# Preparing the mLSTM pairs' queries and decay rows on GpSimd after the weighting instead of before it, and a mask comparison at another place on VectorE

**Trace summary.** One profiled execution on the slowest core, in us unless ns is written; L12 is line 12 of the kernel. 1 busy time (PEld: TensorE's weight loads), 2 busy tenths in 40 slices (PEclk: granted clock), 3 DMA queues, 4 the chain that ended last, 5 costly groups with the idle time before them and its releaser, 6 DMA issues.

```text
span 1234.0 us, 32393 instructions
## 1 busy us (share of the span) xinstructions
PE 1034.0 (84%) x11974; PEld 823.6 (67%) x11974; DVE 855.0 (69%) x1903; ACT 577.1 (47%) x1119; POOL 222.4 (18%) x243
## 2 busy tenths in 40 slices
PE   5788999969888886899899999899998673698756
PEld 5556888746555656778678877678786552466546
DVE  5565777688999996555677675786775477667455
ACT  1223444556666663343565666465655220344243
POOL 3553222100111101331100000000000122343100
PEclk9997999989999998999999999999999785789778
DMA  9200000000000000000000000000000000000001
GB/s 370 93 2 1 1 0 0 0 1 2 0 0 0 0 0 2 2 1 1 2 2 0 0 0 2 2 1 0 0 0 2 0 0 1 1 1 0 1 0 34
DMA packets 5919, 16.13 MB, mean 13 GB/s; under 512 B 729, under 2 KB 4962, under 8 KB 5218
## 3 DMA queue, kind: packets, MB, share of 16 engines
q1 hardware_dynamic: 5858, 15.29, 3.2%
HBM read 14.24 MB, written 1.05 MB: 12 GB/s over the span
## 4 chain that ended last, share of the span: by engine, by line
PE 41%; issue 22%; DVE 18%; DVEq 12%; POOL 3%; ACT 2%; POOLq 2%; PEldq 1%; PEld 0%; ACTq 0%
PE banks L1674 7%; PE banks L1747 4%; PE banks L1719 4%; PE banks L900 3%; PE banks L1136 3%; PE banks L1707 3%; DVEq L1346 2%; PE banks L1358 2%; DVE small L1591 2%; PE banks L1735 1%; DVE xn L333 1%; DVEq L1012 1%; DVE xr L1011 1%; DVE small L1320 1%; DVEq L1830 1%
## 5 line engine op out<-in xcount | busy, mean ns | idle before, releaser
L352 POOL TENSOR_TENSOR rstd<-var,nhalf 128x2 f32<-128x2 f32 x72 | 57.4, 798 | 484.3 <-DVE var L326 484.3
L1682 ACT ACTIVATE work<-banks 128x512 f32<-128x512 f32 x128 | 74.9, 600 | 70.3 <-PE banks L1674 70.3
L1339 ACT ACTIVATE work<-work 128x1024 f32<-128x1024 f32 x64 | 67.7, 1058 | 55.4 <-DVEq L1335 31.6
L1674 PE MATMUL banks<-xT_all,weights 128*128 (+1 forms) x384 | 86.2, 380 | 2.3 <-ACT work L1792 1.8
L374 ACT ACTIVATE xT_all<-banks 128x256 f32 (+1 forms) x72 | 28.3, 393 | 126.3 <-PE banks L363 126.2
L1358 PE MATMUL banks<-ident,work 128*128 128x128 f32 x512 | 69.2, 286 | 17.7 <-DVE work L1349 11.4
L929 ACT ACTIVATE work<-banks,weights 128x256 f32<-128x256 f32 x128 | 53.8, 471 | 57.8 <-PE banks L890 56.9
L1674 PEld LDWEIGHTS banks<-xT_all,weights 128*128 128x128 f32 x384 | 71.5, 190 | 13.7 <-ACT work L1792 2.6
L1358 PEld LDWEIGHTS banks<-ident,work 128*128 128x128 f32 x512 | 61.3, 148 | 24.5 <-DVE work L1349 13.5
L1826 DVE TENSOR_TENSOR work<-banks,neg_mask 128x512 f32<-128x512 f32 x64 | 40.7, 685 | 52.1 <-PE banks L1707 50.7
L1747 PEld LDWEIGHTS banks<-weights,work 128*128 128x128 f32 x512 | 59.0, 193 | 15.0 <-ACT work L1792 14.8
(11 more groups left out here) (311 smaller groups left out, 2427.2 us busy)
## 6 DMA issues: line engine op xcount, KB each, us to landing
weights<-wpack SPq DMA_DIRECT2D x1, 5381.5 KB, 32.7
weights<-wpack SPq DMA_DIRECT2D x1, 2060.0 KB, 13.9
weights<-wpack SPq DMA_DIRECT2D x1, 2049.0 KB, 18.1
weights<-wpack SPq DMA_DIRECT2D x1, 1160.5 KB, 20.5
x_all<-x_in SPq DMA_DIRECT2D x2, 512.0 KB, 4.8
ctxT_all<-ctxT_in SPq DMA_DIRECT2D x1, 1024.0 KB, 6.7
out<-x_all SPq DMA_DIRECT2D x8, 128.0 KB, 1.8
rows<-rows_in SPq DMA_DIRECT2D x1, 832.0 KB
```

Source lines behind the costliest of these rows:

```text
L352: g.tensor_tensor(rstd, var, nhalf[:, 0:2], ALU.pow).then_inc(rstd_ready, 1)
L1339: act.activation(sm[:, u, :], sm[:, u, :], ACT.Exp, scale=scale).then_inc(h["exp"].sem, 1)
L1674: ins = pe.matmul(bank(ring.bank(f"qk{c}"))[:, j * PT:(j + 1) * PT], wt[:, 2 * (c % 4) + j, :], cols(src, p), start=True, stop=True)
L1682: act.activation(dst.rearrange("p c t -> p (c t)"), bank(ring.bank(f"qk{c}")), ACT.Copy) \
```

**Old kernel.**

| what | value |
|---|---|
| median of 3 runs | 1232.04 us (1231.45 to 1235.71) |
| the profiled execution | 1235.71 us, span 1234.0 us |
| mean granted TensorE clock | 0.936 of full speed |
| busy share of the span: PE, DVE, ACT, POOL | 84%, 69%, 47%, 18% |
| the chain that ended last: PE, issue, DVE, POOL | 41%, 22%, 18%, 3% |

**Computes.**

```python
# q = layernorm(x), k = v = ctx
ig, fg = gates of [q, k, v]
cs = jnp.cumsum(log_sigmoid(fg), axis=2)
log_D = causal(cs - swapaxes(cs_shift, -2, -1)) + swapaxes(ig, -2, -1)
max_log_D = jnp.max(log_D, axis=-1, keepdims=True)
D = jnp.exp(log_D - max_log_D)
C = jnp.einsum('bhsd,bhtd->bhst', qh, kh / math.sqrt(DH)) * D
normaliser = jnp.maximum(jnp.abs(jnp.sum(C, axis=-1, keepdims=True)), jnp.exp(-max_log_D))
h = jnp.einsum('bhst,bhtd->bhsd', C / (normaliser + EPS), vh)
h_norm = (h - mean) / jnp.sqrt(var + LN_EPS) * (1.0 + out_w)
x = x + h_norm
```

**Change tried.** On VectorE, the comparison that makes `neg_len` moves from the end of the opening block into the mLSTM layer, ahead of the first `decayed`; the multiplication by -NEG stays where it was. On GpSimd, step p's `queries(p + 2)` and `spread(p + 2)` are issued after the weighting of pair p instead of at the start of the step. No operation is added or left out.

```diff
@@ first_vector
             v.tensor_scalar(neg_mask[:], mask_u8, -NEG, None, ALU.mult)
-            v.tensor_tensor(neg_len[:].rearrange("p (b k) -> p b k", k=S),
-                            iseq[:, None, :].to_broadcast([P, B, S]),
-                            lensf[:, :, None].to_broadcast([P, B, S]), ALU.is_ge)
@@ lstm_vector
-            def masks():
-
-                v.tensor_scalar(neg_len[:], neg_len[:], -NEG, None, ALU.mult)
-                v.drain().then_inc(converted, 1)
+            def masks(part):
+
+                if part == 0:
+                    v.tensor_tensor(neg_len[:].rearrange("p (b k) -> p b k", k=S),
+                                    iseq[:, None, :].to_broadcast([P, B, S]),
+                                    lensf[:, :, None].to_broadcast([P, B, S]), ALU.is_ge)
+                else:
+                    v.tensor_scalar(neg_len[:], neg_len[:], -NEG, None, ALU.mult)
+                    v.drain().then_inc(converted, 1)
...
+            masks(0)
             decayed(0)
             for p in range(PAIRS):
                 v.drain()
...
                 elif p == 0:
-                    masks()
+                    masks(1)
@@ lstm_pool
             for p in range(PAIRS):
-                if p + 2 < PAIRS:
-                    queries(p + 2)
-                    spread(p + 2)
                 g.wait_ge(*hvar_made.at(p, 1))
                 g.tensor_tensor(lstm_hq, lstm_ht, nhalf[:, 0:8], ALU.pow).then_inc(hroot_made.sem, 1)
                 if p >= 1:
@@
                                 lstm_ow.rearrange("p (u d) -> p u d", u=2), ALU.mult).then_inc(weighted.sem, 1)
-                if p + 2 == PAIRS:
+                if p + 2 < PAIRS:
+                    queries(p + 2)
+                    spread(p + 2)
+                elif p + 2 == PAIRS:
                     stage_inputs(g, moe0, 0)
```

**Estimate beforehand.** A loop through TensorE, ScalarE, VectorE and GpSimd was taken to bound the mLSTM layer, with no engine full. The late steps' 25 us and 2 us for the clock, added to the time before, gave 1259 us, range 1251 to 1271.

**Effect.** New time over old: 1.014, so slower.

The changed kernel takes 1251.48 us (median of 4 runs, 1248.86 to 1252.98) where the kernel before takes 1233.88 us beside it (median of 4 runs, 1231.45 to 1236.49). The ratio is 1.014, with a 95% interval of 1.0109 to 1.0171, so it is slower by 13 to 21 us. The profiled execution took 1255.32 us and its span is 1253.6 us, 19.6 us more than before. The busy times of the engines hardly moved (PE 1034.0 to 1032.0, DVE 855.0 to 856.1, POOL 222.4 to 222.7 us): the time is waiting.

What follows compares the result with a forecast made beforehand.

Steps and rivals of the forecast that it cites:

- The steady step: mLSTM layer, a pair step with late queries: heads start at about 64.2 us instead of 60.70, 3.5 us later.
- The sum: All six affected mLSTM steps: 5.6 + 5 x 3.5 = 23 us, plus about 1.8 for the last, 25 us.
- the six steps: mLSTM pairs 2 to 7, products and exponents moving onto the path: first 5.6 us, five at 3.5, last about 1.8 more.
- The sixth: Last affected mLSTM step: faster before, with no queries beside its norm; now it has them, about 1.8 us more.
- The clock: TensorE's gaps of nearly 5 us: exponents at half speed, 1 to 2 us a step, up to 12; 2 counted.
- The mask comparison: VectorE's 2.3 us comparison leaves a waiting stretch and delays only the first decayed product, which has slack: nothing either way.
- The way to the other side: mLSTM layer: spread hides in TensorE's gaps, norm's writes run free of queries: 5 us less, 1227; faster given 0.03.

**Why the prediction was right, and where its terms were off.**

**The main cause.** The prediction said that GpSimd's queries and spread (the masked copies of x, and the left operand of the exponents), prepared one pair later, put TensorE's products and exponents on the loop that paces the mLSTM layer. That is what happened. After the change TensorE waits 30.6 us in six waits for the queries, then needs 3.4 us for products and exponents before the heads, and the last of the layer's eight powers starts 18.4 us later, of a span that is 19.6 us longer. With this reordering alone the kernel took 1253.06 us against 1232.27 (ratio 1.017). With only the spread late it took 1243.66 us, with steps of 9.78 us between the 8.34 of before and the 11.66 of the change; with queries and spread late but issued directly behind the power, the steps took 10.31 us. The step grows with what TensorE still has to do once the late operand is ready, and with how late it is.

**The number owes something to luck.** The median of 1251.48 us lies only 0.5 us above the lower end of the forecast range, 1251 to 1271. The kernel before took 1233.88 us beside it, 1.8 us more than the 1232.04 that the forecast was added to. The increase was 17.6 us, where 27 was forecast and the lower end of the range stood for 19. The direction and the path were right; the size was too high.

**The steady step.** It was forecast as 3.5 us longer, from rows of before at the long durations. Compared at those same durations it came to 11.66 against 8.34 us, 3.3 longer. Of the five affected steps with transposes, only one had the long durations throughout.

**The sum was too high.** Forecast were 25 us for six steps and 2 for the clock, 1259 us in all; measured were 17.6 us by the medians. The mis-sized term is the six steps: 19.9 us instead of 25. The first gave 4.83 instead of 5.6, the last 4.04 instead of 5.3, the four between 11.0 together instead of 14. In the first the heads took the same time in both kernels, but GpSimd's power took 2.14 us instead of 2.55 and one small VectorE operation behind the heads 0.17 instead of 0.45. In three of the six the heads took 1.08 us instead of 1.88 (in a fourth 1.49), and in two the transposes 0.37 instead of 0.62: there the granted clock had gone from 0.50 to 1.00 about the end of the exponents, right ahead of them. Before, the heads took about 1.88 us in five of these six steps. In the four between, the short pieces are worth 2.2 us of the missing 3.0 (0.80 for the heads of two steps, 0.39 for those of a third, 0.25 for one step's transposes). The sixth had short heads and transposes before as well as after, so 1.05 us of the 1.8 forecast as lost there was not lost. The rest of the 1.8 was: before, no queries stood beside that step's norm, whose write took 0.93 us instead of 1.67, and that lead is gone now that the heads wait for queries. A further 1.5 us was won ahead of the first power, where in the timeline the exponents of pair 1 took 1.08 us instead of 1.98 and the heads of pair 0 1.12 instead of 1.92. How much of that belongs to the change is not settled: with the reordering alone those exponents took 1.95 us and those heads 1.12, with the mask's move alone 1.97 and 1.92. The three traces of kernels with both moves all have 1.08 and 1.12, and none of the other four has both, so the two moves together may be what won it; no run tests that.

**The clock had the other sign.** The prediction added 2 us because TensorE's gap would bring the clock down and exponents would run at half speed; what the runs show in its place is the 2.2 us won above. The clock did fall to 0.50 in the gaps, but the exponents took 1.97 us, as they had before the change. The error was to trust the column: before, it reads 1.00 from 40 to 90 us, while exponents take 1.98 and heads 1.88 us, the very durations that go with 0.50 after the change. Busy time of a window of the kernel before, and its next exponents in TensorE's timeline:

```profile
core 0: us, PE busy (x) PEld busy (x) DVE busy (x) ACT busy (x) POOL busy (x), PEclk, DMA share, GB/s
60.00:62.60 2.60, 2.59 (x35) 2.20 (x35) 0.76 (x2) 0.39 (x2) 0.60 (x1) 1.00 0.00 0
...
65.08 1.98 PE L602 MATMUL banks<-work 128*64 128x256 f32 x8 [0.32 <-issue]
```

The window holds the transposes and heads at 60.0 to 62.6 us, at the long durations with 1.00 beside them. With eight extra matmuls in each gap of the changed kernel, the same exponents took 1.08 us and the heads 1.12 in four of the six steps (the granted clock from 90 to 100 us, where one of them lies, is 1.00), and the last power came 8.0 us earlier, so the durations do follow the clock. Then the steps of before were mostly at the lower of the two levels (1.2 GHz) already, whatever the column says, and there was no half speed left to lose. That reading of the kernel before rests on durations alone; the kernel with only the spread late shows the same, 1.97 us of exponents beside a column of 1.00 from 50 to 100 us. The Trainium skill, "TensorE: Matmul & The Clock Gate", section "Seeing it yourself", warns that the clock's trace events "have been observed to be unreliable"; the rows of before fit that.

**The mask comparison.** It was forecast to make no difference, and it makes none: with it alone the ratio was 0.9991 (0.9971 to 1.0011). It was not free of contact, though. Beside GpSimd's copies it took 3.02 us instead of 2.28, and one copy 2.91 instead of 1.03; both had slack, as the first power started only 0.4 us later.

**The way to the other side** was that the spread's work would hide in TensorE's gaps, and that the norm's writes would be 5 us shorter in all because they no longer stand beside the queries. The work doesn't hide: with only the spread late the kernel took 1243.66 us against 1232.27. And the writes stayed beside the queries: after the weighting of pair p stood the queries of pair p+3 before and of pair p+2 now, at the same place, and the norm's write took 1.67 us in both kernels in a steady step. The 0.60 us that it reckoned with is not the write without the queries either, which took 0.93. VectorE's timeline of the kernel before, the norm's write beside weighting and queries, beside the weighting alone, and later with nothing of GpSimd's beside it:

```profile
66.64 1.67 DVE L333 TENSOR_SCALAR xn<-x_all,mv,rstd 128x128 f32<-128x128 f32 x2 [0.31 <-POOL rstd L352]
...
91.67 0.93 DVE L333 TENSOR_SCALAR xn<-x_all,mv,rstd 128x128 f32<-128x128 f32 x2 [0.31 <-POOL rstd L352]
...
112.31 0.60 DVE L333 TENSOR_SCALAR xn<-x_all,mv,rstd 128x128 f32<-128x128 f32 x2
```

With queries and spread issued directly behind the power, and so ahead of the norm, the write did take 0.93 us, but it was no longer what the heads waited for.

**What stays open.** The whole time is blurred by about 9 us of differences in the unchanged layers (1124.3 to 1133.4 us behind the last power), so filling TensorE's gaps with extra matmuls (ratio 1.0113) and moving the queries up behind the power (1.0149) are not told apart from the change (1.014) by the whole time, only by the stretch of the trace. Why the clock rises in one step and not in the next, in one and the same kernel, was not tested.

**What to carry to other kernels.**

Where an engine in a loop prepares operands a step ahead, look for whom the work at a given place is: the same instruction at the same place in the queue can cost nothing when it is for the step after next; here it cost 3.3 us a step when it was for the next. Price such a move as the time from the operand's readiness through all that the in-order consumer must still do before the loop's own work, less the wait that is already there. And before adding a clock term, check the durations of one shape against runs at both levels, since here the column read full speed where the durations were those beside 0.50 in other traces.

**What was not expected of the hardware.**

- TensorE's same instructions come in two durations within one kernel: exponents 1.98 and 1.08 us, heads 1.88 and 1.08, transposes 0.62 and 0.37, values of a pair 1.22 and 0.71. The granted clock beside the short ones is 1.00; beside the long ones it is 0.50 after the change, but 1.00 before.
- A VectorE norm write of two 128x128 pieces took 0.60 us alone, 0.93 beside GpSimd's weighting of 0.72 us, and 1.67 beside the weighting and 1.04 us of queries. The Trainium skill, "SBUF — State Buffer", section "Who interferes with whom", says of VectorE and GpSimd that "only the shared port pair causes contention, and it's an exclusive lock"; the trace agrees: in the step of 66.64 us the write's first piece ended at 67.31, as the weighting ended (67.22), and its second at 68.31, as the queries ended (68.22). The comparison of 2.28 us and the copy of 1.03 became 3.02 and 2.91 when they met: in the changed kernel the copy began at 41.65 under the comparison and ended at 44.56, 0.9 us after the comparison's end at 43.66.
